# A decoder layer on eight cores: rstd by Ln and Exp on ScalarE, zero fills as ScalarE copies, and a new order of steps

## The chip, the cores and the metric

The kernel runs on the eight cores of one Trainium2 chip. Each core takes four of the 32 batch items (B = 4) and works on them alone. The time is the device time of the slowest core in microseconds (us), as a median over runs. A core has TensorE (PE in the profile), VectorE (DVE), ScalarE (ACT), GpSimd (POOL) and SyncE (SP), which issues DMAs.

## The reference

A decoder layer on 128 tokens of 128 features, 16 heads of 8 features: x gets causal self-attention over a window of 32, then cross-attention to a context, then a quantised feed-forward part.

```python
x = x + self_attention(layernorm(x), gamma, beta, W_qkv, W_out)   # a second layernorm and a residual inside
x = x + cross_attention(layernorm(x), ctx, ctx)
x = x + ffn(layernorm(x), w_gate, w_up, w_down)

layernorm(x) = (x - mean) / sqrt(var + 1e-5)
self:  qkv = xn @ W_qkv.T; softmax(q k / sqrt(8), where 0 <= row - col <= 32); @ v; @ W_out.T
cross: softmax(q ctx / sqrt(8)) @ ctx
ffn:   g = quant(x) @ ternary(w_gate).T; u = quant(x) @ ternary(w_up).T
       h = relu(g)**2 * u;   quant(h) @ ternary(w_down).T
quant(x): scale = 127 / max(max|x|, 1e-5); round(x * scale) / scale
```

## The kernel before

The program is one list of steps per engine. `ORDER_TEXT` holds words such as `s1.0.2@2345`: step s1, part 0, item 2, in PSUM banks 2, 3, 4 and 5. Each engine takes from this one list, in its order, the steps that are its own (`run`), and waits on semaphores for what it needs; so an engine that waits holds all that stands behind it. The wait for a bank to come free follows from the list too.

Steps, in the order in which an item goes through them:

- sstats, spow, z (DVE, POOL, DVE): mean and variance of x, 1/sqrt of it, the normalised x. The items are taken in three groups: item 0, item 1, items 2 and 3. sbase (POOL) makes the residual.
- zT, xn, k0 or kp, qp, v (PE, ACT, then PE): transpose, gamma and beta, and the projections to keys, queries and values. Item 0's keys are spread over four head slots by sk1 (DVE, straight from PSUM), those of items 1 to 3 go by ktake (ACT) and sk2 (POOL). vtake, qtake (ACT) take values and queries out of PSUM.
- s1, smax, snT, sntake, sneg, s2 (PE, DVE, PE, ACT, PE, PE): first scores with the mask, of which smax takes the maxima; these are transposed and subtracted (sneg) from the second scores s2, which have keys down the partitions. The mask is added by PE: 16 matmuls from `seen` (L579) ahead of the 16 of the scores (L592).
- sexp, spv, stake, sOT, snorm, sOn, sonT, sP, x1: exponentials (ACT), products with the values (PE), the turn back and the division by the sum (DVE), W_out (PE), and the residual (DVE).
- xstats, xpow, xq, cT, c1, cmax, c2, cnT, cneg, cexp, cpv, cOT, cnorm, x2: the same for the cross-attention, with c_k1 made by ck1 (POOL) and c_v by cv (POOL). xpow is POOL's; the last item's sum is lx2, on DVE.
- fstats, fpow, centre, fmax, great, inv, fac, fprod, shift, xqT, gate, up, relu, square, gated, hmax, hgreat, hinv, hfac, hshift, hT, dn, yscale, y, store: the feed-forward part. great, inv and fac are DVE operations on one column that make the quantisation factor; hgreat, hinv, hfac the same for the hidden layer; fprod is five one-column operations on POOL.

wsum, wmean and wround round the weights; warm is a matmul of zeros that nothing reads. s_v and c_v, the values between zeros, get zeros and ones by POOL memsets (`fill`, L331 to L333).

## Time and profile before

| what | value |
|---|---|
| median of 3 runs | 71.43 us (70.88 to 71.49) |
| the profiled execution | 70.36 us |
| its span on the slowest core (core 5) | 68.5 us, so 1.9 us lie around it |
| spans of the eight cores | 68.0 to 68.5 us |
| busy: PE, DVE, ACT, POOL | 55.3, 46.2, 38.9, 35.9 us |

The rows below are of core 5, where nothing else is said. "Idle before" in a row is the time in which that engine did nothing ahead of it, and the arrow names what ended the wait. PEld is the weight load that goes ahead of a matmul. An f32 matmul stands as two entries, so 16 of them read x32.

### The profile page before, as it was taken

To read this page: it belongs to the slowest core of one execution; us is meant where nothing else is said; L and a number is where in the kernel's file an instruction comes from. 1 tells how busy PE (TensorE), PEld (TensorE's weight loads), DVE (VectorE), ACT (ScalarE), POOL (GpSimd) and SP (SyncE) were. 2 spreads that over 40 slices of the span, in tenths; PEclk is the share of its full clock that TensorE was granted. 3 is DMA by queue.
4 is the path that set the end of the run, shared out by engine and by line. 5 is a ranking of instruction groups with operands and counts; after the bars stand their busy time and mean duration, and the time that the engine had idled before them with its cause. 6 is when DMAs were issued, how large, how long until landed. Compare 5 with 4: busy or idle time off the path is not lost.

```text
span 68.5 us, 2594 instructions; the slowest of 8 cores (68.0 to 68.5 us)
## 1 busy us (share of the span) xinstructions
PE 55.3 (81%) x1052; PEld 34.3 (50%) x1052; DVE 46.2 (67%) x130; ACT 38.9 (57%) x76; POOL 35.9 (52%) x101
## 2 busy tenths in 40 slices
...
PEclk9999999999999999999999999999999999999655
...
DMA packets 2091, 2.25 MB, mean 33 GB/s; under 512 B 160, under 2 KB 1824, under 8 KB 2080
## 3 DMA queue, kind: packets, MB, share of 16 engines
q1 hardware_dynamic: 2080, 2.10, 11.4%
q8 instruction: 8, 0.13, 0.7%
...
## 4 chain that ended last, share of the span: by engine, by line
PE 38%; DVE 23%; POOL 17%; ACT 10%; issue 8%; DVEq 0%; POOLq 0%
PE psum L671 8%; DVE c_neg L872 5%; PE psum L609 5%; PE psum L628 3%; PE psum L619 3%; POOL s_rstd L368 3%; POOL s_rstd L358 3%; ACT hidden L534 3%; ACT hidden L542 2%; PE psum L779 2%; PE psum L684 2%; PE psum L592 2%; DVE hidden L956 2%; PE psum L788 2%; DVE s_neg L872 2%
## 5 line engine op out<-in xcount | busy, mean ns | idle before, releaser
L872 DVE TENSOR_REDUCE c_neg<-psum 128x8 bf16<-128x1024 f32 x8 | 9.4, 1218 | 1.9 <-PE psum L619 1.9
L498 ACT ACTIVATE s_exp<-psum 128x1024 f32<-128x1024 f32 x8 | 8.1, 1034 | 1.9 <-PE psum L648 1.9
L498 ACT ACTIVATE c_exp<-psum 128x1024 f32<-128x1024 f32 x8 | 7.7, 1017 | 0.7 <-PE psum L648 0.7
L872 DVE TENSOR_REDUCE s_neg<-psum 128x8 bf16<-128x512 f32 x8 | 5.1, 685 | 1.9 <-PE psum L592 1.9
L671 PE MATMUL psum<-c_exp,c_v 128*32 128x128 f32 x128 | 5.2, 278 | 0.7 <-ACT c_exp L498 0.5
L671 PEld LDWEIGHTS psum<-c_exp,c_v 128*32 128x32 f32 x128 | 3.1, 109 | 4.3 <-ACT c_exp L498 3.4
L348 POOL TENSOR_SCALAR c_var<-c_mv 128x1 f32<-128x1 f32 x4 | 0.8, 191 | 8.0 <-DVE c_mv L844 7.9
L619 PE MATMUL psum<-c_k,c_q 32*128 32x512 f32 x32 | 4.6, 637 | 0.3 <-DVE c_o L885 0.2
L671 PE MATMUL psum<-s_exp,s_v 128*32 128x128 f32 x128 | 4.7, 277 | 0.1
L628 PE MATMUL psum<-c_q,c_k 32*128 32x128 f32 x128 | 4.7, 283 | 0.0
L609 PE MATMUL psum<-s_q,s_k 32*128 32x128 f32 x128 | 4.7, 283 | 0.0
L693 PE MATMUL psum<-zeros 128*128 128x512 bf16 x13 | 4.7, 455 | 0.0
L779 PE MATMUL psum<-ident,hidden 128*128 128x128 f32 x16 | 2.9, 307 | 2.2 <-ACT hidden L542 2.2
L895 DVE TENSOR_TENSOR x<-psum,base 128x128 f32<-128x128 f32 x4 | 1.1, 284 | 5.1 <-PE psum L739 5.1
L609 PEld LDWEIGHTS psum<-s_q,s_k 32*128 32x128 f32 x128 | 3.9, 186 | 0.9 <-issue 0.9
L628 PEld LDWEIGHTS psum<-c_q,c_k 32*128 32x128 f32 x128 | 3.9, 186 | 0.8 <-DVE c_neg L872 0.8
L458 ACT ACTIVATE xnT<-psum,w 128x128 f32<-128x128 f32 (+1 forms) x3 | 1.5, 493 | 4.7 <-PE psum L701 4.7
L505 ACT COPY s_oT<-psum 128x256 f32<-128x256 f32 x4 | 1.5, 372 | 4.6 <-PE psum L671 4.6
L671 PEld LDWEIGHTS psum<-s_exp,s_v 128*32 128x32 f32 x128 | 3.2, 109 | 1.7 <-ACT s_exp L498 1.0
L592 PE MATMUL psum<-s_k,s_q 32*32 32x256 f32 x128 | 3.8, 445 | 0.3 <-POOL s_k L386 0.3
L779 PEld LDWEIGHTS psum<-ident,hidden 128*128 128x128 f32 x16 | 1.8, 150 | 3.4 <-issue 2.3
L436 POOL TENSOR_TENSOR x<-c_o,x 128x128 f32<-128x128 f32 x3 | 1.4, 453 | 3.7 <-DVE c_o L885 3.7
...
## 6 DMA issues: line engine op xcount, KB each, us to landing
w<-in_w_second SPq DMA_DIRECT2D x1, 832.0 KB, 7.5
...
```

Source lines behind the costliest of these rows:

```text
L358: G.tensor_tensor(s_rstd[:, 0, items], s_var[:, 0, items], minus_half[:, 0:len(each_of(p))], ALU.pow)\
L368: G.tensor_tensor(s_rstd[:, 1, items], s_var[:, 1, items], minus_half[:, 0:len(each_of(p))], ALU.pow)\
L498: nc.scalar.activation(exp[:, g % EXPS, 2 * half:2 * half + 2, :], two_banks(scores, g, half), ACT.Exp, scale=SCALE).then_inc(emptied[scor ...
L534: nc.scalar.activation(hidden[:, g, :], hidden[:, g, :], ACT.Square).then_inc(h_squared, 1)
L592: last = mm(bank("s1", g, i)[by_head(c, BLOCK), 0:HPC * SEEN], s_q[rows, queries], s_k1[rows, g, :, first:first + SEEN], start=False, stop ...
L609: mm(bank("s2", g, i)[:, by_head(j, S)], s_k1[rows, g, j, :], s_q[rows, token(g)], start=False, stop=False, skip_group_check=True)
L619: last = mm(bank("c1", g, i), c_q[rows, g, :], c_k1[rows, :, token(g)], start=True, stop=True, skip_group_check=True)
L628: mm(bank("c2", g, i)[:, by_head(j, S)], c_k1[rows, j, token(g)], c_q[rows, g, :], start=(j == 0), stop=False, skip_group_check=True)
L671: last = mm(to[VC * two:VC * (two + 1), by_head(i, S)], v[:, g].rearrange("p h c -> p (h c)")[:, first:first + VC], exp[:, g % EXPS, 2 * i ...
L693: mm(bank("warm", i), zeros[:, 0:128], zeros[:], start=True, stop=True, skip_group_check=True)
L779: last = tr(bank("hT", g)[:, at], hidden[:, g, at], ident[:])
L872: V.tensor_reduce(neg[:, g, 2 * half:2 * half + 2, 0:HPC], two_banks(name, g, half)[:, :, 0:HPC * width] .rearrange("p i (j k) -> p i j k" ...
```

## The change

- The first layernorm's 1/sqrt is made on ScalarE, as Exp(-0.5 Ln(v)); POOL keeps the one of the residual (sbase).
- ScalarE writes the zeros of s_v and c_v by copies from a tile of zeros; POOL writes the ones alone. ScalarE also issues two DMAs (w_first, which SP issued second, and ctx_t, which SP issued fifth) and one table load by hand, all ahead of the copies.
- Item 1's keys go the way of item 0's: sk1 on DVE from PSUM (`EARLY = 2`).
- The mask of the first scores is 4 matmuls of 128 columns and 4 of 32, for 16 of 32.
- The limit of the quantisation is a constant in fac, and hfac takes the limit from f_small; great and hgreat leave DVE, and their operations go to POOL, into fprod (six operations) and yscale (two).
- The last item's sum x2 also gives its own total, from which centre takes the mean, so that it doesn't wait for fstats.
- The order is new, with 20 warm matmuls for 13.

ScalarE at the start of the program, before (ACT_TABLE_LOAD is a table load, L485 takes the mask out of PSUM, L458 is xn, L464 qtake):

```order
L451 ACT_TABLE_LOAD
L451 ACTIVATE table_scrap<-minus_half 128x1
L485 CAST seen<-psum 128x224
L458 ACTIVATE xnT<-psum,w1 128x128
L464 COPY s_q<-psum 128x128
```

These five are now preceded and partly replaced. ScalarE at the start, now (L451 and L453 are sfill and cfill, L463 and L466 the Ln and Exp of spow, L500 the mask, L473 xn):

```order
L441 DMA w1<-in_w_first 128x386
L442 DMA c_kT<-in_ctx_t 128x512
L444 ACT_TABLE_LOAD
L451 CAST s_v<-zeros 128x68x9
L453 CAST s_v<-zeros 128x4x9
L451 CAST c_v<-zeros 128x68x9
L453 CAST c_v<-zeros 128x4x9
L463 ACTIVATE s_var<-s_mv,eps_s 128x1
L466 ACTIVATE s_rstd<-s_var 128x1
L500 CAST seen<-psum 128x224
L473 ACTIVATE xnT<-psum,w1 128x128
```

ScalarE's Ln and Exp for item 0 stand behind two DMAs, the load and four copies. VectorE in the same place, from z of item 0 on, before (sstats is BN_STATS and BN_AGGR, sk1 the TENSOR_TENSOR on s_k1):

```order
L858 TENSOR_SCALAR z<-x_in,s_mv,s_rstd 128x128
L850 BN_STATS s_bn<-x_in 128x6
L853 BN_AGGR s_mv<-s_bn 128x2
L864 TENSOR_TENSOR s_k1<-psum,of_slot 128x512
L850 BN_STATS s_bn<-x_in 128x6 x2
L853 BN_AGGR s_mv<-s_bn 128x2 x2
L858 TENSOR_SCALAR z<-x_in,s_mv,s_rstd 128x128
```

Item 0's sk1 stands behind the statistics of item 1 alone. VectorE from z of item 0 on, now (L872 and L875 are sstats, L880 z, L886 sk1):

```order
L880 TENSOR_SCALAR z<-x_in,s_mv,s_rstd 128x128
L872 BN_STATS s_bn<-x_in 128x6
L875 BN_AGGR s_mv<-s_bn 128x2
L872 BN_STATS s_bn<-x_in 128x6 x2
L875 BN_AGGR s_mv<-s_bn 128x2 x2
L880 TENSOR_SCALAR z<-x_in,s_mv,s_rstd 128x128
L886 TENSOR_TENSOR s_k1<-psum,of_slot 128x512
```

All the statistics, and z of item 1, now stand ahead of item 0's sk1. TensorE in the self-attention, from item 1's first scores on, before (L579 is the mask and L592 the first scores, L671 spv, L684 sOT, L637 a turn of maxima, L718 a value projection, L732 sOn, L603 the mask of the second scores):

```order
L592 MATMUL psum<-s_k1,s_q 32x256 x16
L671 MATMUL psum<-s_exp,s_v 32x128 x16
L579 MATMUL psum<-seen,ident_4 32x256 x16
L592 MATMUL psum<-s_k1,s_q 32x256 x16
L579 MATMUL psum<-seen,ident_4 32x256 x16
L592 MATMUL psum<-s_k1,s_q 32x256 x16
L684 MATMUL psum<-ident,s_oT 128x128 x2
L637 MATMUL psum<-ident_b,s_neg 128x128 x2
L718 MATMUL psum<-w1,xnT 128x128 x3
L732 MATMUL psum<-ident,s_o 128x128
L603 MATMUL psum<-seen,ident_4 32x512 x16
```

The first scores of items 1, 2 and 3 stand before any second scores of these items. TensorE from the same first scores on, now (L592 and L598 are the mask, L611 the first scores, L690 spv, L622 and L628 the second scores with their mask, L656 a turn of maxima, L703 sOT, L667 the subtraction):

```order
L611 MATMUL psum<-s_k1,s_q 32x256 x16
L690 MATMUL psum<-s_exp,s_v 32x128 x16
L592 MATMUL psum<-seen,unit 128x256 x4
L598 MATMUL psum<-seen,ident_4 32x256 x4
L611 MATMUL psum<-s_k1,s_q 32x256 x16
L622 MATMUL psum<-seen,ident_4 32x512 x16
L628 MATMUL psum<-s_q,s_k1 128x128 x16
L656 MATMUL psum<-ident_b,s_neg 128x128
L703 MATMUL psum<-ident,s_oT 128x128 x2
L656 MATMUL psum<-ident_b,s_neg 128x128
L667 MATMUL psum<-s_negT,ident_4 128x128 x16
L622 MATMUL psum<-seen,ident_4 32x512 x16
```

Item 1's second scores now stand where item 3's first scores stood, and the three value projections have gone ahead of this stretch. VectorE at the last item's quantisation, before (L912 is lx2, L842 and L844 fstats, L923 centre, L956 item 1's gated, L927 fmax, L934 great, L939 inv, L943 fac, L949 lshift):

```order
L912 TENSOR_TENSOR x2<-c_o,x1 128x128
L842 BN_STATS f_bn<-x2 128x6
L844 BN_AGGR f_mv<-f_bn 128x2
L923 TENSOR_SCALAR xc<-x2,f_mv 128x128
L956 TENSOR_TENSOR hidden<-hidden,psum 128x512
L927 TENSOR_REDUCE f_small<-xc 128x1
L934 TENSOR_SCALAR f_small<-f_small,f_rstd 128x1
L939 RECIPROCAL f_small<-f_small 128x1
L943 TENSOR_SCALAR f_small<-f_small,f_rstd 128x1
L949 TENSOR_SCALAR xr<-xc,f_small 128x128
```

Statistics and item 1's gated stand within the chain from lx2 to lshift. VectorE in the same place, now (L934 is lx2, L947 centre, L955 fmax, L960 inv, L864 and L866 fstats, L966 fac, L972 lshift, L989 hinv and L994 hfac of item 0):

```order
L934 SCALAR_TENSOR_TENSOR x2,f_small<-c_o,x1 128x128
L989 RECIPROCAL h_small<-h_small 128x1
L947 SCALAR_TENSOR_TENSOR xc<-f_small,x2 128x128
L955 TENSOR_REDUCE f_small<-xc 128x1
L994 TENSOR_SCALAR h_small<-h_small,f_small 128x1
L960 RECIPROCAL f_small<-f_small 128x1
L864 BN_STATS f_bn<-x2 128x6
L866 BN_AGGR f_mv<-f_bn 128x2
L966 TENSOR_SCALAR f_small<-f_small 128x1
L972 TENSOR_SCALAR xr<-xc,f_small 128x128
```

The statistics have moved behind the reciprocal, great and item 1's gated are out of the row, and two one-column operations of item 0's hidden layer have come in. The diff, cut to its core:

```diff
+EARLY = 2
 ORDER_TEXT = """
-qp.0.0@1 sbase.2.0 sk1.0.0 v.0.0@2 qtake.0.0 spow.0.1 vtake.0.0 sstats.0.2 s1.0.0@6701 sbase.0.1 z.0.1 s2.0.0@4523
...
+warm.6.0@7 sbase.2.0 xn.0.0 sstats.0.1 qp.0.0@0 sstats.0.2 spow.0.1 sbase.0.1 k0.0.0@1 qtake.0.0 v.0.0@2 z.0.1
...
             sp.dma_start(x_in[:, 0:GROUPS[0][1], :], x_v[:, 0:GROUPS[0][1], :]).then_inc(x_first, 16)
-            sp.dma_start(w1[:], w_first).then_inc(w1_in, 16)
             sp.dma_start(x_in[:, GROUPS[0][1]:B, :], x_v[:, GROUPS[0][1]:B, :]).then_inc(x_others, 16)
             sp.dma_start(w2[:], w_second).then_inc(w2_in, 16)
-            sp.dma_start(c_kT[:], ctx_t).then_inc(kT_in, 16)
...
             def fq(g, i):
                 sm, at = f_small[:, g], g * N_FSCALED
+                pool.wait_ge(f_maxed, g + 1)
+                pool.wait_ge(f_powed, g + 1)
+                G.tensor_scalar(sm[:, 0:1], sm[:, 8:9], f_rstd[:, g, 0:1], EPS, ALU.mult, ALU.max).then_inc(f_great, 1)
                 pool.wait_ge(f_great, g + 1)
...
         @block.scalar
         def _(act):
-            act.wait_ge(half_set, 1)
-            nc.scalar.activation(table_scrap[:], minus_half[:, 0:1], ACT.Exp).then_inc(table_in, 1)
+            act.dma_start(w1[:], w_first).then_inc(w1_in, 16)
+            act.dma_start(c_kT[:], ctx_t).then_inc(kT_in, 16)
+            nc.scalar.preload_act_table_set("natural_log_exp_and_others")
+            def surround(v, signal):
+                def step(g, i):
+                    if i == 0:
+                        act.wait_ge(zeros_set, 1)
+                        nc.scalar.copy(v[:].rearrange("p b h c -> p (b h) c")[:, :, VALUES:2 * VALUES],
+                                       zeros[:, 0:1].unsqueeze(2).to_broadcast([128, B * (H + 1), VALUES])).then_inc(signal, 1)
+                        nc.scalar.copy(v[:, :, H, 0:VALUES],
+                                       zeros[:, 0:1].unsqueeze(2).to_broadcast([128, B, VALUES])).then_inc(signal, 1)
+                return step
+            def spow(p, i):
+                items = items_of(p)
+                if p == 0:
+                    act.wait_ge(eps_set, 2)
+                act.wait_ge(s_stats, N_STATS * GROUPS[p][1])
+                nc.scalar.activation(s_var[:, 0, items], s_mv[:, items, 1], ACT.Ln, bias=eps_s[:, 0:1], scale=1.0 + EPS)\
+                    .then_inc(s_powed, 1)
+                act.wait_ge(s_powed, 2 * p + 1)
+                nc.scalar.activation(s_rstd[:, 0, items], s_var[:, 0, items], ACT.Exp, scale=-0.5).then_inc(s_powed, 1)
...
             def s_first(g, i):
-                    for c in range(BLOCKS):
-                        first = BAND if c else BAND + BLOCK
-                        mm(bank("s1", g, i)[by_head(c, BLOCK), 0:HPC * SEEN], ident_4[rows, :],
+                    mm(bank("s1", g, i)[:, 0:HPC * SEEN], unit[rows, :],
...
             def last_x2(g, i):
-                V.tensor_tensor(x2[:, g, :], c_o[:, g, :], x1[:, g, :], ALU.add).then_inc(last_c_summed, 1)
+                V.scalar_tensor_tensor(out=x2[:, g, :], in0=c_o[:, g, :], scalar=1.0, in1=x1[:, g, :], op0=ALU.mult,
+                                       op1=ALU.add, accum_out=f_small[:, g, 9:10]).then_inc(last_c_summed, 1)
...
             def factor(g, i):
                 dve.wait_ge(f_inverse, g + 1)
-                V.tensor_scalar(f_small[:, g, 2:3], f_small[:, g, 1:2], f_rstd[:, g, 0:1], 127.0, ALU.mult, ALU.mult)\
+                V.tensor_scalar(f_small[:, g, 2:3], f_small[:, g, 1:2], 127.0, 127.0 * EPS ** -1.5, ALU.mult, ALU.min)\
```

## Rows read from the trace of the kernel before

**Rows 1.** Spans of two cores, with their mean granted TensorE clock.

```profile
core 1: 68.0 us, clock 1.000
core 5: 68.5 us, clock 0.966
```

**Rows 2.** Stretches: length; busy (count) of PE, PEld, DVE, ACT, POOL; clock; DMA.

```profile
0.00:14.66 14.66, 10.19 (x154) 6.36 (x155) 9.29 (x29) 6.18 (x15) 12.12 (x42) 1.00 0.48 126
14.66:30.57 15.91, 15.25 (x439) 10.52 (x440) 7.34 (x19) 8.57 (x18) 11.88 (x19) 1.00 0.01 4
30.57:50.33 19.76, 18.72 (x361) 11.55 (x361) 16.02 (x39) 11.82 (x24) 5.90 (x18) 1.00 0.01 3
50.33:66.56 16.23, 11.11 (x101) 5.90 (x100) 13.50 (x46) 12.33 (x21) 6.04 (x23) 0.92 0.04 12
```

**Rows 3.** Chain that ended last, in part: start, length, what.

```profile
13.51 1.01 POOL s_k L386
...
14.66 0.73 PE psum L592 x32
...
19.08 0.82 PE psum L718 x6
```

**Rows 4.** Timeline of PE: start, length, engine, line, operation, [idle before].

```profile
18.87 0.22 PE L637 MATMUL psum<-ident_b,s_neg 128*128 128x128 bf16 x1 [0.20 <-DVE s_neg L872]
...
30.34 0.30 PE L732 MATMUL psum<-ident,s_o 128*128 128x128 f32 x1 [0.40 <-DVE s_o L885]
...
42.73 0.64 PE L671 MATMUL psum<-c_exp,c_v 128*32 128x128 f32 x16 [0.18 <-ACT c_exp L498]
```

**Rows 5.** Timeline of the start, all engines.

```profile
0.72 1.28 ACT L451 ACT_TABLE_LOAD   x1 [0.72 <-PEq L1026]
1.63 0.42 SPq L303 DMA_DIRECT2D x_in<-in_x  x1
2.02 0.20 ACT L451 ACTIVATE table_scrap<-minus_half 128x1 f32<-128x1 f32 x1
2.10 0.48 SPq L304 DMA_DIRECT2D w<-in_w_second  x1
4.56 0.35 DVE L858 TENSOR_SCALAR z<-x_in,s_mv,s_rstd 128x128 f32<-128x128 f32 x1 [0.96 <-POOL s_rstd L358]
5.78 0.29 DVE L850 BATCH_NORM_STATS2 s_bn<-x_in 128x6 f32<-128x128 f32 x1 [0.87 <-DMA x_in<-in_x]
6.16 1.19 PE L710 MATMUL psum<-xnT,w 128*128 128x128 f32 x4 [0.23 <-ACT xnT L458]
7.04 0.69 DVE L864 TENSOR_TENSOR s_k<-psum,of_slot 128x512 f32<-128x512 f32 x1 [0.75 <-PE psum L710]
7.97 1.40 PE L592 MATMUL psum<-s_k,s_q 32*32 32x256 f32 x32
12.53 1.04 ACT L498 ACTIVATE s_exp<-psum 128x1024 f32<-128x1024 f32 x1
13.85 0.41 ACT L464 COPY s_q<-psum 128x256 f32<-128x256 f32 x1
```

**Rows 6.** Timeline, one ScalarE operation on 512 elements.

```profile
49.35 0.63 ACT L534 ACTIVATE hidden<-hidden 128x512 f32<-128x512 f32 x1
```

**Rows 7.** DMA issues: size, time from issue to landing.

```profile
w<-in_w_second SPq DMA_DIRECT2D x1, 832.0 KB, 7.5
```

**Rows 8.** Timeline of DVE at the last item's quantisation.

```profile
56.23 0.67 DVE L956 TENSOR_TENSOR hidden<-hidden,psum 128x512 f32<-128x512 f32 x1
...
57.20 0.21 DVE L934 TENSOR_SCALAR f_small<-f_small,f_rstd 128x1 f32<-128x1 f32 x1
```

**Rows 9.** The last y: first of core 1, then of core 5.

```profile
65.68 0.35 DVE L990 SCALAR_TENSOR_TENSOR y_out<-psum,h_small,x 128x128 f32<-128x128 f32 x1 [0.56 <-PE psum L788]
...
66.21 0.35 DVE L990 SCALAR_TENSOR_TENSOR y_out<-psum,h_small,x 128x128 f32<-128x128 f32 x1 [0.68 <-PE psum L788]
```

**Rows 10.** The page's row of TensorE's granted clock, 40 slices of the span.

```profile
PEclk9999999999999999999999999999999999999655
```

More of the change, by code:

```diff
@@ L68 @@
-cnorm.0.2 shift.0.1 cneg.0.3 gated.0.0 xqT.0.1@7 cexp.0.3 warm.4.0@6 x2.0.2 warm.5.0@6 hmax.0.0 cexp.1.3 cpv.0.3@6
-fstats.0.2 centre.0.2 fpow.0.2 xqtake.0.1 fmax.0.2 cpv.1.3 hgreat.0.0 hinv.0.0 yscale.0.0 gate.0.1@7 great.0.2
-ctake.0.3 up.0.1@0 inv.0.2 fprod.0.2 relu.0.1 fac.0.2 cOT.0.3@1 hfac.0.0 warm.6.0@6 hshift.0.0 cnorm.0.3 warm.7.0@6
-lx2.0.3 square.0.1 fstats.0.3 hT.0.0@1 shift.0.2 centre.0.3 fpow.0.3 htake.0.0 gated.0.1 xqT.0.2@7 xqtake.0.2 fmax.0.3
-dn.0.0@1 great.0.3 gate.0.2@0 inv.0.3 fprod.0.3 up.0.2@7 fac.0.3 relu.0.2 lshift.0.3 hmax.0.1 xqT.0.3@6 square.0.2
@@ L73 @@
-warm.8.0@5 warm.9.0@5 hgreat.0.1 xqtake.0.3 gated.0.2 yscale.0.1 gate.0.3@0 up.0.3@6 hmax.0.2 relu.0.3 warm.10.0@7
-warm.11.0@7 hgreat.0.2 square.0.3 warm.12.0@7 hinv.0.1 yscale.0.2 hinv.0.2 hfac.0.1 gated.0.3 hshift.0.1 hfac.0.2
-hmax.0.3 hshift.0.2 hT.0.1@0 hgreat.0.3 htake.0.1 hinv.0.3 yscale.0.3 hT.0.2@6 hfac.0.3 hshift.0.3 dn.0.1@0 htake.0.2
-y.0.0 hT.0.3@7 y.0.1 store.0.0 dn.0.2@6 store.0.1 htake.0.3 y.0.2 store.0.2 dn.0.3@7 y.0.3 store.0.3
+const.0.0 warm.0.0@7 negs.0.0 fill.0.0 warm.1.0@7 slots.0.0 sfill.0.0 warm.2.0@7 slots.1.0 const.1.0 warm.3.0@7
```

157 lines of the change are left out of this document (80 added, 77 removed).

## Prediction

> **What bounds the kernel now.** I read the spans first. They differ by 0.5 us between core 1 and core 5, and so does the mean granted clock [rows 1]. Core 5 decides the time, so all that follows is read there.
>
> Second, the table by stretches, cut where the chain of waits passes from one kind of work to another [rows 2]. The reader is to see which engine is nearly full in each. Up to 14.66 us TensorE is busy for 10.19 us, so 4.5 us of it are idle. From there to the first cross-attention scores (30.57) it is busy for 15.25 of 15.91 us; in the cross-attention (to 50.33) for 18.72 of 19.76; in the feed-forward tail for only 11.11 of 16.23, where VectorE (13.50) and ScalarE (12.33) are the fuller ones.
>
> Third, the chain that ended last. The first scores of item 1 start at 14.66, 0.14 us after POOL has spread that item's keys (13.51 + 1.01) [rows 3]. Then the chain stays nearly always on TensorE. What it does not get is idle time before a turn of maxima (0.20) and before an output turn (0.40) [rows 4]: these two are 0.6 of the 0.66 us that this stretch has idle.
>
> The execution shown took 70.36 us and its last y ended at 66.56 [rows 9], so 3.8 us come after it or lie around the span. I take these as unchanged. The sum is a shift of that end, and I put the same shift on the median of the runs, 71.43, which stands 1.1 us above the execution shown.
>
> **The change, part by part.**
>
> *a. The front.* ScalarE starts at 0.72 [rows 5]. It issues two DMAs; SyncE's issues stand 0.47 apart (1.63 to 2.10), so the table load starts near 0.72 + 0.94 = 1.66 and ends 1.28 later, at 2.94 [rows 5]. Then four fills. No row shows a copy with a broadcast source. A ScalarE operation on one element a row takes 0.20 [rows 5] and one on 512 takes 0.63 [rows 6], so an element costs 0.43 / 511 = 0.84 ns. A fill of 68 x 9 = 612 is 0.71 and one of 36 is 0.23; twice both is 1.88. Neighbours overlap a little, so ScalarE is free at about 4.6. (Ends: 4.3 if each overlaps its neighbour by 0.17; 5.6 if the broadcast doubles an element's cost on the long ones, 1.0 more.) Ln and Exp are one column, 0.20 each, so z starts near 5.05, where it started at 4.56 [rows 5]: **+0.5**. The keys are now projected behind the queries; the two projections took 1.19 [rows 5], so half of that, **+0.5**, goes on too. VectorE's sk1, 0.69, then starts near 8.0 where it was at 7.04, and item 0's first scores near 8.9 where they were at 7.97 [rows 5].
>
> Against this: those scores took 1.40 there, and the same 32 took 0.73 for item 1 [rows 3, 5]. The granted clock reads 1.00 for that whole stretch [rows 2], so it does not say why. The warm matmuls now start as soon as `zeros` is set, and I take it that the scores then run at the later duration: **-0.67**. If not, this stays at 0. The rest of item 0's way to its exponentials was 12.53 - 7.97 = 4.56 [rows 5]; without the 0.67, and without 0.45 that I let go for item 1's projections standing in it (a guess, with 0 for its end), they start near 12.4.
>
> From there to item 1's first scores: an exponential of 1.04, the take of items 2 and 3's keys and one of queries (0.41 each [rows 5]), 0.2 of overlap off, and 0.35 for TensorE, the 0.14 to its start [rows 3] and a mask put at 0.2: together 2.0. Now it is 14.66 - 12.53 = 2.13. POOL's spreading of item 1's keys is no longer in it, since VectorE does it from PSUM. So the front gives 12.4 + 2.0 = 14.4: **a = -0.3**, with ends -0.8 (fills nearly free) and +0.9 (the scores stay slow and half of the 1.0 comes on top). The three value projections are moved into this stretch, at nothing, because TensorE has 4.5 us idle there; without that cover they'd cost their 0.82 again [rows 3].
>
> *b. Self-attention, item 1's first scores to the first cross-attention scores.* Out of it go the three value projections, 0.82 [rows 3], and one output turn, 0.30 [rows 4]: -1.12, on an engine that is full. Idle time of 0.66: the 0.20 goes, since item 1's second scores now stand where TensorE waited for maxima, and the 0.40 goes, since the turn that waited stands behind c1 of item 0. What is late next is the last item's maxima, as its first scores now come later: I give back half, +0.3. **b = -1.45**, ends -1.8 and -1.0. The new mask is eight matmuls for sixteen; its cost I put at nothing, since the mask stands where the engine waited for keys or banks.
>
> *c. Cross-attention.* The output turn comes in here: +0.30. c1 of item 2 now stands ahead of the subtraction of item 1, which waits for VectorE's maxima. TensorE's waits here are of the size of 0.18 [rows 4]; I take two more, +0.4. **c = +0.7**, ends +0.2 and +1.3, the upper one if it becomes as much idle again as the stretch has (19.76 - 18.72 = 1.04 [rows 2]). Gate, up and a turn of item 0 go from here to the tail, where TensorE has 5 us idle; what this stretch is shorter by, the tail begins with, so I count it in neither.
>
> *d. Tail.* In the chain from the last item's x2 to its quantised value stand item 1's gated (0.67) and great (0.21, 0.25 from start to start) [rows 8]. Both leave it; the statistics only change places. In come two one-column operations of item 0, +0.4 by the 0.21 [rows 8]. **d = -0.5**, ends 0 and -0.9. POOL makes great now, beside it: nobody but its own products waits for it, and those are wanted only after the hidden layer's maximum.
>
> *e. Clock.* At the end the granted clock falls to five and six tenths [rows 10], and the last y stands at 66.21 on core 5 and 65.68 on core 1 [rows 9], whose mean clock is 1.000 [rows 1]. Six warm matmuls now stand behind the third item's up projection and more in the end. I take half the difference, **e = -0.25**, ends 0 and -0.53.
>
> Sum: -0.3 - 1.45 + 0.7 - 0.5 - 0.25 = **-1.8**: 68.6 against the 70.36 of the execution shown, and **69.6 us** against the median. Its own range is 68.8 to 70.4.
>
> **Rivals.**
>
> *The order gives its idle time back* (chance 0.20). Term b keeps only its work (-1.12) and c is at its upper end (+1.3): -0.3 - 1.12 + 1.3 - 0.5 - 0.25 = -0.9, so 70.5. For it: both attentions are nearly full, so whatever is taken out early meets the maxima of VectorE (16.02 of 19.76 [rows 2]). Against it: 0.82 of b is work that has gone.
>
> *More than forecast* (0.09). Front, self-attention and clock at their good ends: -0.8 - 1.8 + 0.7 - 0.5 - 0.53 = -2.9, so 68.5.
>
> *The table load holds ScalarE longer* (0.04). The Exp behind the load in the profile started at 2.02, and 0.72 + 1.28 = 2.00 [rows 5]: nothing lies between. If something did, as long again as a load (1.28), the fills and with them z would be later by that much: -1.8 + 1.3 = -0.5, so 70.9. The Trainium skill ("ScalarE: Activation LUTs", What ACT_TABLE_LOAD costs) says this: a load of about 1283 ns and then a drain of about 1380 ns. By that rule the sum would be -0.4. The trace agrees on the load and shows no drain behind it. That the change would need further loads, with Ln beside Exp, is excluded by the order: one load stands in it.
>
> *Slower: the other items' x comes late* (0.09). VectorE now has the statistics of items 1 to 3 and z of item 1 ahead of item 0's sk1. If x lands at L, sk1 starts no earlier than L plus three pairs of statistics (0.29 and about 0.2 each) and a z of 0.35, L + 1.8. Before, x had landed by 5.78 [rows 5]. sk1 is due at 8.0, so up to L = 6.2 nothing is lost, and at L = 8.0 the whole gain is gone. ctx_t, which was issued behind everything else needed here, now starts on another engine at once, and shares the way with x. If x came only with w_second, 2.10 + 7.5 = 9.6 [rows 5, 7], sk1 would start at 11.4: +3.4 - 1.8 = +1.6, so 73.0. For it: the front has no other cover. Against it: x is issued one place earlier on SyncE, and is a quarter of w_second (192 KB, three items of 128 x 128 x 4 bytes, against 832 [rows 7]). The Trainium skill ("DMA: Bandwidth & Descriptors", Issuing engines are not separate DMA queues) says that DMAs of different engines run on the same 16 DMA engines and interleave; no row before shows two engines issuing.
>
> The forecast itself has 0.58.
>
> **How the numbers follow.** The likeliest is 69.6. Below 68.4 lies part of the larger gain, above 71.0 the late x; so 68.4 to 71.0. About 1%, 0.7 us, is what a measurement of this kernel can tell from no change. Faster by that is below 70.7: forecast 0.54, first rival 0.13, more than forecast 0.09, table 0.01: 0.77. Slower is the late x but for its mild cases, with what else I can't name: 0.09. The rest is 0.14.
>
> **What would show it.** In the changed profile: ScalarE's Ln near 4.6 and z near 5.05; first scores at 8.9, 0.7 long (1.4 shows that the warm matmuls did nothing); statistics of items 1 to 3 starting before 6.2; exponentials at 12.4, item 1's scores at 14.4, c1 of item 0 near 28.8, the last subtraction of the cross-attention near 49, the last y ended near 64.8. A busy TensorE of over 18.9 us between c1 and that subtraction with idle time over 1.5 speaks for the first rival. The forecast is wrong if the statistics wait for x beyond 7 us, or if the end still shows five tenths of the clock and waits as long.

## The result and the profile after

The changed kernel takes 72.32 us (median of 4 runs, 71.94 to 72.63) against 71.18 for the kernel before: 1.016 times as long, interval 1.008 to 1.024. (Some runs of a kernel take over 1.5% longer than its fastest; the ratios here and below leave them out, the medians do not.) 69.6 was forecast, with 68.4 to 71.0 for its range: it is slower, and the forecast was wrong. What differs most from before is the spread of the cores. Before, they lay within 0.5 us [rows 1]; now they lie between 67.0 and 70.2. Two of them, with their mean granted clock:

```profile
core 5: 67.0 us, clock 1.000
core 6: 70.2 us, clock 1.000
```

Core 5 is 1.5 us faster than it was. Core 6 decides the time. The prediction was worked out on core 5, and there the last y ends at 65.02 for 66.56, 1.54 earlier for the 1.8 of the forecast; by the terms below, that agreement is luck. The table by stretches of core 6, cut at the same places as [rows 2] (item 1's first scores, c1 of item 0, the last subtraction, the last y; columns as there):

```profile
0.00:18.78 18.78, 14.65 (x147) 8.92 (x151) 9.59 (x32) 8.78 (x24) 10.87 (x36) 1.00 0.36 99
18.78:33.63 14.85, 14.17 (x424) 9.80 (x421) 7.49 (x19) 7.39 (x16) 8.66 (x14) 1.00 0.02 4
33.63:52.82 19.19, 17.43 (x356) 11.41 (x360) 14.56 (x31) 11.59 (x23) 5.29 (x16) 1.00 0.01 3
52.82:68.21 15.39, 12.13 (x116) 6.30 (x106) 13.33 (x46) 13.14 (x23) 9.30 (x33) 1.00 0.04 12
```

The front of core 5 in the same table:

```profile
0.00:15.72 15.72, 12.93 (x148) 7.45 (x152) 9.58 (x32) 8.84 (x24) 10.77 (x36) 1.00 0.43 118
```

Against [rows 2], the three later stretches are shorter: 15.91 to 14.85, 19.76 to 19.19, 16.23 to 15.39, together 2.5 us. They are the same on core 5 to about 0.1 us. All of the loss, and all of the spread, is in the front: 14.66 before, 18.78 now on core 6 and 15.72 on core 5.

What happens there on core 6, first by the transfers (size, time from issue to landing), then by the timeline of its front:

```profile
c_kT<-in_ctx_t ACTq DMA_DIRECT2D x1, 256.0 KB, 6.6
...
x_in<-in_x SPq DMA_DIRECT2D x1, 192.0 KB, 7.0
```

```profile
1.64 1.28 ACT L444 ACT_TABLE_LOAD   x1 [1.64 <-PEq L1043]
...
2.94 0.74 ACT L451 CAST s_v<-zeros 128x612 f32<-128x612 bf16 x1
...
4.49 0.29 ACT L463 ACTIVATE s_var<-s_mv,eps_s 128x1 f32<-128x1 f32 x1
...
5.05 0.35 DVE L880 TENSOR_SCALAR z<-x_in,s_mv,s_rstd 128x128 f32<-128x128 f32 x1 [0.66 <-ACT s_rstd L466]
...
5.55 0.45 PE L720 MATMUL psum<-ident,z 128*128 128x128 f32 x1 [1.23 <-DVE z L880]
...
8.14 0.29 DVE L872 BATCH_NORM_STATS2 s_bn<-x_in 128x6 f32<-128x128 f32 x1 [2.73 <-DMA x_in<-in_x]
...
9.51 0.69 DVE L886 TENSOR_TENSOR s_k<-psum,of_slot 128x512 f32<-128x512 f32 x1
9.64 0.47 PE L720 MATMUL psum<-ident,z 128*128 128x128 f32 x1 [1.37 <-DVE z L880]
...
10.62 1.45 PE L611 MATMUL psum<-s_k,s_q 32*32 32x256 f32 x32
...
12.49 2.09 PE L628 MATMUL psum<-s_q,s_k 32*128 32x128 f32 x32
...
16.74 1.13 PE L729 MATMUL psum<-xnT,w 128*128 128x256 f32 x4
```

ScalarE's Ln and z of item 0 stand where the prediction put them (4.6 and 5.05). But x of items 1 to 3, which had landed by 5.78 [rows 5], is there at 8.14 only; its transfer takes 7.0 us. VectorE waits 2.73 us for it, with item 0's sk1 behind it, and TensorE, which had waited 1.23 us for the z of item 0, waits 1.37 us for that of item 1. Then TensorE does the 32 second scores of item 0 in 2.09 us; at its full rate they take 1.17 to 1.19, as on core 5 below. The same places on core 5, where x came earlier:

```profile
6.00 0.29 DVE L872 BATCH_NORM_STATS2 s_bn<-x_in 128x6 f32<-128x128 f32 x1 [0.66 <-DMA x_in<-in_x]
...
7.90 0.69 DVE L886 TENSOR_TENSOR s_k<-psum,of_slot 128x512 f32<-128x512 f32 x1 [0.44 <-PE psum L729]
...
9.02 1.45 PE L611 MATMUL psum<-s_k,s_q 32*32 32x256 f32 x32
...
10.90 1.19 PE L628 MATMUL psum<-s_q,s_k 32*128 32x128 f32 x32
```

So two losses part core 6 from core 5: sk1 is 1.6 us later (9.51 for 7.90), and up to item 1's first scores TensorE loses another 1.5, 0.9 of it in the second scores. Core 1 has the second loss alone: its x came at 6.53 and its sk1 at 7.91, and yet its second scores took 2.09 and its last y ended 1.9 us after that of core 5. The first x is later too: its statistics start at 2.9 to 4.1 us over the cores, where they started at 2.5 to 2.9 before. Here that stays mostly hidden, since z waits for ScalarE's fills (z at 5.00 to 5.22).

### The profile page after: what moved, and what is told of

Its sections match the earlier page's. It is cut to its first block, busy times and chain, and to the rows that moved or that the text cites. A ratio compares the mean times of both kernels' runs of the same rounds, so it can differ in the third digit from the quotient of the medians.

```text
span 70.2 us, 2551 instructions; the slowest of 8 cores (67.0 to 70.2 us)
## 1 busy us (share of the span) xinstructions
PE 58.4 (83%) x1027; PEld 36.4 (52%) x1027; DVE 45.0 (64%) x126; ACT 40.9 (58%) x84; POOL 34.1 (49%) x98
## 3 DMA queue, kind: packets, MB, share of 16 engines
q1 hardware_dynamic: 1792, 1.64, 7.8%
## 4 chain that ended last, share of the span: by engine, by line
PE 54%; ACT 19%; DMA 10%; DVE 9%; issue 5%; SPq 1%; DVEq 0%
DMA x_in<-in_x 10%; PE psum L690 9%; PE psum L628 8%; PE psum L638 5%; PE psum L647 5%; PE psum L611 4%; ACT c_exp L513 4%; DVE c_neg L894 3%; ACT hidden L544 3%; PE psum L729 3%; PE psum L703 3%; ACT s_exp L513 3%; PE psum L622 2%; ACT hidden L549 2%; PE psum L667 2%
## 5 line engine op out<-in xcount | busy, mean ns | idle before, releaser
L712 PE MATMUL psum<-zeros 128*128 128x512 bf16 x20 | 7.0, 466 | 1.2 <-DVE zeros L823 1.2
L505 ACT CAST s_negT<-psum 128x128 bf16<-128x128 f32 x4 | 1.1, 266 | 10.0 <-PE psum L656 9.9
L628 PE MATMUL psum<-s_q,s_k 32*128 32x128 f32 x128 | 5.6, 321 | 0.0
L628 PEld LDWEIGHTS psum<-s_q,s_k 32*128 32x128 f32 x128 | 4.7, 220 | 1.2 <-issue 1.2
L690 PE MATMUL psum<-c_exp,c_v 128*32 128x128 f32 x128 | 4.5, 276 | 1.0 <-ACT c_exp L513 1.0
L690 PE MATMUL psum<-s_exp,s_v 128*32 128x128 f32 x128 | 4.7, 277 | 0.2 <-ACT s_exp L513 0.2
L690 PEld LDWEIGHTS psum<-c_exp,c_v 128*32 128x32 f32 x128 | 3.2, 109 | 2.9 <-ACT c_exp L513 1.9
L905 DVE RECIPROCAL s_rs<-psum 128x16 f32<-128x16 f32 x4 | 1.0, 250 | 4.9 <-PE psum L703 4.9
L690 PEld LDWEIGHTS psum<-s_exp,s_v 128*32 128x32 f32 x128 | 3.1, 109 | 2.0 <-ACT s_exp L513 1.2
L611 PE MATMUL psum<-s_k,s_q 32*32 32x256 f32 x128 | 4.1, 444 | 0.0
L729 PE MATMUL psum<-xnT,w 128*128 128x128 f32 (+1 forms) x12 | 3.7, 438 | 0.2 <-ACT xnT L473 0.2
L720 PE MATMUL psum<-ident,z 128*128 128x128 f32 x4 | 1.6, 441 | 2.6 <-DVE z L880 2.6
L712 PEld LDWEIGHTS psum<-zeros 128*128 128x128 bf16 x20 | 2.0, 109 | 3.1 <-DVE zeros L823 1.2
```

Of the source, the lines that this page charges most:

```text
L611: last = mm(bank("s1", g, i)[by_head(c, BLOCK), 0:HPC * SEEN], s_q[rows, queries], s_k1[rows, g, :, first:first + SEEN], start=False, stop ...
L628: mm(bank("s2", g, i)[:, by_head(j, S)], s_k1[rows, g, j, :], s_q[rows, token(g)], start=False, stop=False, skip_group_check=True)
L690: last = mm(to[VC * two:VC * (two + 1), by_head(i, S)], v[:, g].rearrange("p h c -> p (h c)")[:, first:first + VC], exp[:, g % EXPS, 2 * i ...
L712: mm(bank("warm", i), zeros[:, 0:128], zeros[:], start=True, stop=True, skip_group_check=True)
L720: last = tr(bank("zT", p)[:, t * S:(t + 1) * S], z[:, g, :], ident[:])
L729: mm(bank(step, p)[:, 0:len(each_of(p)) * S], weights, xnT[:, tokens_of(p)], start=True, stop=True, skip_group_check=True).then_inc(filled ...
```

## The experiments

Theory A was that x comes late since ctx_t, now issued at once from a second engine, shares the way with it. Theory B was that the new front and TensorE's slow beginning lose the time whatever x does. A table of all runs, the starts taken from the timeline of the eight cores (us; x others: first statistics of item 1; front: start of item 1's first scores). The tail, in the text below, goes from the last subtraction to the end of the last y.

| kernel | median | ratio to before (interval) | x others | second scores take | front |
|---|---|---|---|---|---|
| before | 71.18 | | 5.7 to 6.6 | 1.2 to 1.4 | 14.6 to 14.7 |
| the change | 72.32 | 1.016 (1.008 to 1.024) | 6.0 to 8.3 | 1.2 to 2.1 | 15.7 to 18.8 |
| e1 | 70.67 | 0.996 (0.991 to 1.001) | 5.7 to 7.0 | 1.2 to 2.1 | 14.0 to 17.6 |
| e2 | 70.16 | 0.988 (0.982 to 0.995) | 4.8 to 5.9 | 1.7 to 2.1 | 15.1 to 17.2 |
| e3 | 72.67 | 1.025 (1.017 to 1.033) | 9.6 (core 1) | 1.2 to 2.1 | 16.4 to 19.5 |
| e4 | 72.96 | 1.020 (1.007 to 1.033) | 5.9 to 8.1 | 1.2 to 2.1 | 14.7 to 16.9 |
| e5 | 68.98 | 0.968 (0.961 to 0.976) | 4.8 to 5.7 | 1.17 | 13.9 to 16.2 |
| e6 | 69.96 | 0.982 (0.977 to 0.988) | 4.8 to 5.5 | 1.2 to 2.1 | 15.0 to 16.5 |
| e7 | 71.47 | 1.001 (0.996 to 1.005) | 4.8 to 5.7 | 1.2 to 2.1 | 14.9 to 16.4 |
| e9 | 71.37 | 0.980 (0.973 to 0.986) | 5.6 to 9.0 | 1.17, 1.88 | 14.2 to 18.7 |
| e10 | 69.32 | 0.962 (0.952 to 0.973) | 4.8 to 5.4 | 1.17 | 13.8 to 14.6 |
| e11 | 69.34 | 0.972 (0.966 to 0.979) | 5.1 to 6.4 | 1.17 | 15.0 to 16.9 |
| e12 | 67.79 | 0.950 (0.944 to 0.956) | 4.5 to 5.8 | 1.17 | 13.6 to 14.7 |

e8 gave 72.16 (70.69 to 72.72) and no ratio; it is read by its tail, below. The ratio of e9 rests on its two lowest runs of ten, those of e4 and e10 on the two lowest of four.

**e1, all transfers back on SyncE.**

```diff
-            act.dma_start(w1[:], w_first)
-            act.dma_start(c_kT[:], ctx_t)
+            sp.dma_start(w1[:], w_first)          # second, as before
+            sp.dma_start(c_kT[:], ctx_t)          # fifth, as before
```

> The changed kernel with all six input transfers back on SyncE, in the order of the kernel before; ScalarE issues none. Theory A (late x: ctx_t, started at once from a second engine, takes bandwidth from the x of items 1 to 3, which landed at 8.1 us on the slowest core for 5.8 before): x lands at 5.7 to 6.6 on all cores, item 0's sk1 starts by 7.3, and the time is 68.8 to 70.2. Theory B (the loss is in the new front order and in TensorE's slow beginning, whatever x does): x lands early all the same, but the time stays at 71.3 to 72.6, as TensorE's second scores of item 0 still take 1.7 to 2.1 us on some cores.

The time fell by 1.65 us, to 70.67, between the two forecasts. A holds in part, but x came at up to 7.0 us and sk1 as late as 8.37 (core 0), where A said 6.6 and 7.3. Core 2 (x at 5.65, first scores in 0.85 us) had its last y at 63.25, earlier than any core of the kernel before; core 4 (x at 5.85) had its second scores in 2.09 us and its last y at 65.49. B's slow beginning is there as well.

**e2, ctx_t alone back on SyncE, behind w_second.**

```diff
-            act.dma_start(c_kT[:], ctx_t)
+            sp.dma_start(c_kT[:], ctx_t)          # behind w2
```

> The changed kernel with ctx_t alone back on SyncE, behind w_second; w_first stays on ScalarE. Theory A in its narrow form (it is ctx_t that x shares the way with): x lands by 6.5, time 69.0 to 70.5. If w_first beside x is enough to make it late, x lands at 7 or later and the time is above 71.3. Theory B: 71.3 to 72.6 with x early.

This names the transfer. With w_first still on ScalarE, x of the other items takes 3.0 us for 7.0 on core 6 (2.9 to 4.2 over the cores, for 4.8 to 7.2) and has landed by 4.8 to 5.9. Core 6 of this kernel, the transfer and then the timeline, and last the first x on core 3:

```profile
x_in<-in_x SPq DMA_DIRECT2D x1, 192.0 KB, 3.0
```

```profile
1.15 1.28 ACT L444 ACT_TABLE_LOAD   x1 [1.15 <-PEq L1043]
...
4.50 0.35 DVE L880 TENSOR_SCALAR z<-x_in,s_mv,s_rstd 128x128 f32<-128x128 f32 x1 [0.67 <-ACT s_rstd L466]
4.76 0.29 DVE L872 BATCH_NORM_STATS2 s_bn<-x_in 128x6 f32<-128x128 f32 x1
...
7.40 0.69 DVE L886 TENSOR_TENSOR s_k<-psum,of_slot 128x512 f32<-128x512 f32 x1 [0.61 <-PE psum L729]
...
8.52 1.45 PE L611 MATMUL psum<-s_k,s_q 32*32 32x256 f32 x32
...
10.40 2.09 PE L628 MATMUL psum<-s_q,s_k 32*128 32x128 f32 x32
```

```profile
4.45 0.29 DVE L872 BATCH_NORM_STATS2 s_bn<-x_in 128x6 f32<-128x128 f32 x1 [1.69 <-DMA x_in<-in_x]
```

VectorE no longer waits for the x of items 1 to 3. The edit does a second thing: with one issue less ahead of it, the table load starts at 1.15 for 1.64, and z of item 0 stands at 4.50 for 5.05 on core 6. And the first x is still late, at 3.25 to 4.45 for 2.7 in e1: that goes with w_first. The slowest core, core 3, is the one with the latest first x. TensorE still takes 1.45 and 2.09 us for scores that take 0.85 and 1.17 at the full rate (e5).

**e4, the kernel before with this one part of the change.**

```diff
-            sp.dma_start(w1[:], w_first)
-            sp.dma_start(c_kT[:], ctx_t)
+            act.dma_start(w1[:], w_first)         # both ahead of the table load
+            act.dma_start(c_kT[:], ctx_t)
```

> The kernel before with one part of the change alone: w_first and ctx_t issued by ScalarE. Theory A: x of items 1 to 3 lands at 6.5 to 8.3, by core, and since item 0's sk1 stands behind item 1's statistics there too, it starts at up to 8.7 for 7.04; time 71.8 to 73.0 for the 71.2 before. Theory B: 70.9 to 71.5, no change.

A's numbers came: 2.0% slower, with x at 5.9 to 8.1. Core 4, on VectorE:

```profile
8.14 0.29 DVE L850 BATCH_NORM_STATS2 s_bn<-x_in 128x6 f32<-128x128 f32 x1 [2.73 <-DMA x_in<-in_x]
...
8.56 0.68 DVE L864 TENSOR_TENSOR s_k<-psum,of_slot 128x512 f32<-128x512 f32 x1
```

sk1 starts 1.5 us later than in [rows 5], behind the late x, in a kernel in which only the two issues have moved. With e2, which parts ctx_t from w_first, that settles A. The 2.0% are not ctx_t's alone: the first x is late here too (3.1 to 3.9), and z of item 0 stands at 5.06 on core 4 for 4.56.

**e3, item 0 freed of the others.**

```diff
-xn.0.0 sstats.0.1 qp.0.0@0 sstats.0.2 spow.0.1 ... k0.0.0@1 qtake.0.0 v.0.0@2 z.0.1 ... sk1.0.0 zT.0.1@3
+xn.0.0 qp.0.0@0 k0.0.0@1 qtake.0.0 v.0.0@2 sk1.0.0 vtake.0.0 sstats.0.1 spow.0.1 ... s2.0.0@4523 zT.0.1@6
```

> The changed kernel with transfers as they are, but with item 0's steps freed of item 1's: qtake and sk1 of item 0 ahead of the statistics and the Ln and Exp of items 1 to 3, and the turn of item 1's z behind item 0's scores. Theory A with the chain through these queues: x still lands at 7 to 8.3, but item 0's first scores start at 8.9 to 9.1 on every core (10.6 on the slowest before), and the time falls by 0.5 to 1.5, to 70.8 to 71.8; not by all of it, since item 1 still waits for x. If the late x costs through item 1 alone, 72.0 to 72.6.

A miss for the first form of A; the time stands at the end of the second form's 72.0 to 72.6. Item 0's scores did start at 9.03 on core 0, but the time is no better than the change's. The wait moved to item 1: its projections stand behind a later turn, TensorE stays at half rate through them, and item 1's first scores come at 19.54. A row of that stretch:

```profile
16.67 2.01 PE L729 MATMUL psum<-xnT,w 128*128 128x256 f32 x4
```

The same four took 1.13 on core 6 of e2. In this kernel the statistics stand behind sk1, so x's landing is seen on core 1 alone, where they wait for it until 9.62.

**e5, TensorE kept at work in the front.**

```diff
-... seentake.0.0 z.0.0 sbase.1.0 zT.0.0@0 warm.6.0@7 ... v.0.0@2 z.0.1 ... zT.0.1@3 vtake.0.0
+... seentake.0.0 warm.20.0@7 warm.21.0@7 z.0.0 sbase.1.0 zT.0.0@0 warm.6.0@7 warm.22.0@7 ...
+... v.0.0@2 warm.23.0@7 warm.24.0@7 z.0.1 ... zT.0.1@3 warm.25.0@7 vtake.0.0
```

> The kernel e2_ctx_last (70.2 us) with six more warm matmuls in the front: two ahead of item 0's turn, one behind it, two ahead of item 1's turn and one behind that, where TensorE stood idle 0.2 to 0.7 us at a time. Theory C (TensorE runs its first 9 to 16 us at half its rate because it stands idle again and again between the first warm matmuls and item 0's scores; an unbroken beginning brings the full rate earlier): item 0's second scores take 1.17 us on nearly all cores (1.66 to 2.09 in e2), item 1's first scores start 1.0 to 1.8 earlier, time 68.4 to 69.3. Theory D (the full rate comes when it comes, whatever TensorE does): the second scores stay at 1.7 to 2.1, the added matmuls only delay, time 70.2 to 71.0.

Six matmuls of zeros, on top of e2, bring 1.2 us: 68.98. Core 6 (the projections to keys and queries, the first scores, the second):

```profile
6.65 0.68 PE L729 MATMUL psum<-xnT,w 128*128 128x128 f32 x4
...
8.50 0.85 PE L611 MATMUL psum<-s_k,s_q 32*32 32x256 f32 x31
...
9.63 1.17 PE L628 MATMUL psum<-s_q,s_k 32*128 32x128 f32 x32
```

The full rate is there at 6.65, where these projections took 1.19 in the change; so it is on five of the cores, while on the others they take 1.02 to 1.19. On all eight the first scores take 0.85 and the second 1.17. Theory C holds: what TensorE does at 3 to 8 us sets when its full rate comes. The slowest core is core 2, whose first x came at 4.29.

**e6, without the four earliest warm matmuls.**

```diff
-const.0.0 warm.0.0@7 negs.0.0 fill.0.0 warm.1.0@7 ... warm.2.0@7 slots.1.0 const.1.0 warm.3.0@7
+const.0.0 negs.0.0 fill.0.0 ... slots.1.0 const.1.0
```

> e2_ctx_last without the four warm matmuls ahead of the mask (TensorE idle until 3.0 us). Theory C in the form that what counts is an unbroken stretch of work: the early four are followed by idle time and bring nothing, second scores as in e2, time 69.8 to 70.6. If what counts is any work early on, the full rate comes later still: 70.8 to 71.5. If the early ones do harm: below 69.8.

69.96 against 70.16 in e2, and the second scores still take 1.8 to 2.1 on five cores. Followed by idle time, the early four bring nothing; they don't seem to harm either.

**e7, the value projections back in the self-attention.**

```diff
-v.0.1@7 sneg.0.0 ... vtake.0.1 ... v.0.2@6 ... vtake.0.2 ... s1.0.2@2345 sk2.0.3 stake.0.0 s2.0.1@6701
+sneg.0.0 ... s1.0.2@2345 v.0.1@6 sk2.0.3 stake.0.0 vtake.0.1 v.0.2@7 vtake.0.2 s2.0.1@6701
```

> e2_ctx_last with the value projections of items 1 to 3 moved from the front back into the self-attention, behind item 2's first scores. The prediction's step (they are hidden in the front, and cost 0.82 in the self-attention): item 1's first scores start at the same time, the stretch from there to c1 of item 0 is 15.6 for 14.8, time 70.7 to 71.2. Its rival (TensorE is already the bound in the front where they stand, so they were never hidden): the scores start about 0.8 earlier and the stretch is 0.8 longer, time 69.8 to 70.6.

The stretch from item 1's first scores to c1 is 16.29 on every core for 14.73 to 14.91 in e2, so some 1.5 and not 0.8 longer. The stretch and the mask of item 1's second scores, on core 0:

```profile
15.96:32.25 16.29, 15.05 (x431) 10.41 (x427) 7.94 (x21) 7.77 (x17) 8.64 (x14) 1.00 0.01 4
```

```profile
20.38 0.44 PE L622 MATMUL psum<-seen,ident 32*32 32x512 bf16 x16 [0.56 <-DVE s_neg L894]
```

Besides the projections' own time, TensorE stands idle 0.56 us behind them, ahead of item 1's second scores. The row names VectorE's maxima, which ended last; but the banks that these scores need are those that ScalarE takes the values from (until 20.23) and those of item 1's own maxima, done by 18.3. The front gives back only 0.3: with second scores of 1.17 on both, item 1's first scores follow the start of item 0's second scores after 4.49 us on core 1 here and after 4.80 on core 0 of e5. The step "hidden in the front" is right but for that 0.3.

**e8, without the warm matmuls of the tail.** All of warm.7 to warm.19 are taken out of e2.

> e2_ctx_last without the thirteen warm matmuls of the tail. The prediction's term e (they hold the clock up): the granted clock falls on most cores in the last 8 us, the stretch from the last subtraction to the last y is 15.9 to 17 for 15.38, time 70.6 to 71.8. Rival (they do nothing): 15.3 to 15.5, time 69.9 to 70.4.

The stretch of the tail on core 0, and the page's row of the granted clock (core 6):

```profile
50.72:67.36 16.64, 10.83 (x102) 6.70 (x92) 13.33 (x46) 13.14 (x23) 9.30 (x33) 0.80 0.04 11
```

```profile
PEclk9999755589999999999999999999999855555555
```

The tail takes 16.6 to 17.4 us for 15.38 in e2, and the clock is at five tenths to the end. In all four runs the mean granted clock of the cores is between 0.85 and 0.95, where e2 has 0.95 to 1.00. So the warm matmuls do hold the clock up, as step e has it. But this is what all thirteen hold off; the kernel before had nine of them in its tail, and what the four more are worth, e8 doesn't show.

**e9, the change with e5's six matmuls and nothing else.** The diff is that of e5, on the changed kernel.

> The changed kernel with the six added warm matmuls of e5_busy_front and nothing else: ctx_t still starts from ScalarE at once, so x of items 1 to 3 still lands at 6 to 8.3 us, by core. It parts the two losses. If TensorE's half rate is a loss of its own, next to the late x: item 0's second scores take 1.17 us on most cores, item 1's first scores start at 14.2 to 16.6, time 69.8 to 70.9 (e5 69.0, the change 72.3). If the late x is the whole cause of the half rate, and six matmuls can't fill a wait of that length: the second scores stay at 1.7 to 2.1 on the cores with late x, time 71.3 to 72.4.

By its rows it parts the two, in favour of a loss of its own; the median, 71.37, lies in the other theory's range, as one core with a very late x sets the time. On seven cores the second scores take 1.17, with x at up to 8.03; core 3 alone, with x at 8.99, has them in 1.88. TensorE on core 0 and then on core 3 (turn of item 1's z and second scores; on core 3 the projections ahead of them as well), and last a stretch of core 3, with the clock after POOL's column:

```profile
9.48 0.33 PE L720 MATMUL psum<-ident,z 128*128 128x128 f32 x1 [1.40 <-DVE z L880]
...
11.47 1.17 PE L628 MATMUL psum<-s_q,s_k 32*128 32x128 f32 x32
```

```profile
6.65 0.68 PE L729 MATMUL psum<-xnT,w 128*128 128x128 f32 x4
...
10.50 0.33 PE L720 MATMUL psum<-ident,z 128*128 128x128 f32 x1 [2.51 <-DVE z L880]
...
13.23 1.88 PE L628 MATMUL psum<-s_q,s_k 32*128 32x128 f32 x32
```

```profile
11.00:15.00 4.00, 3.94 (x89) 2.79 (x88) 2.63 (x6) 0.32 (x1) 3.53 (x9) 0.57 0.02 6
```

After 1.40 us idle TensorE is still at its full rate; after 2.51 it does the turn at that rate and then falls, to a mean of 0.57 from 11 to 15 us. Item 1's first scores start at 16.3 on core 0 (x at 7.97), for 18.78 on core 6 of the change (x at 8.14): with the 0.2 us between the two x taken off, the half rate was worth some 2.3 there. Its runs lie between 69.67 and 72.95; that x comes late by a different amount in each is likely, but only one execution's trace is there.

**e10, item 1's gated back in the last item's chain.**

```diff
-warm.11.0@7 fstats.0.3 ... lshift.0.3 gated.0.1 square.0.2
+warm.11.0@7 gated.0.1 fstats.0.3 ... lshift.0.3 square.0.2
```

> e5_busy_front with item 1's gated moved back into the last item's chain on VectorE (behind the reciprocal). The prediction's term d (the chain on VectorE sets the end, and gated's 0.67 in it counts in full): the tail is 16.05 us for 15.38, time 69.5 to 69.9. Rival, from the trace of e5 (the last item's value is turned by 55.55, but ScalarE, busy without a gap, takes it only at 55.89, so 0.34 of it is hidden): tail 15.6 to 15.8, time 69.2 to 69.5. If ScalarE alone sets the tail: no change, 68.7 to 69.1.

The tail is 15.8 for 15.4 on every core: 0.39 of gated's 0.69. The times (69.32 for 68.98) are too spread to tell 0.4. The tail on core 0 in e10, and ScalarE on core 0, in e5 and then in e10:

```profile
48.37:64.15 15.78, 11.95 (x116) 6.29 (x105) 13.39 (x46) 13.25 (x23) 9.31 (x33) 1.00 0.04 11
```

```profile
55.78 0.62 ACT L549 ACTIVATE hidden<-hidden 128x512 f32<-128x512 f32 x1
56.30 0.35 ACT L539 ACTIVATE xqT<-psum,minus_round 128x128 bf16<-128x128 f32 x1
```

```profile
56.85 0.37 ACT L539 ACTIVATE xqT<-psum,minus_round 128x128 bf16<-128x128 f32 x1 [0.28 <-PE psum L772]
```

In e5 ScalarE takes the last item's turned value without idle time before it, so VectorE's chain had slack; in e10 it waits.

**e11, 1/sqrt back on POOL.** Based on e5, code shortened; for item 0, POOL takes it ahead of the residual's.

```diff
-            nc.scalar.activation(s_var..., ACT.Ln, ...) ; nc.scalar.activation(s_rstd..., ACT.Exp, scale=-0.5)
+            G.tensor_scalar(s_var..., ALU.mult, ALU.add) ; G.tensor_tensor(s_rstd..., minus_half..., ALU.pow)
```

> e5_busy_front with 1/sqrt of the first layernorm back on POOL (add and pow), the zero fills staying on ScalarE. If the Ln and Exp on ScalarE are worth something of their own (POOL's pow takes 0.56 and stands in a row with the residual's): z of item 1 and of items 2 and 3 come 0.3 to 1 later, time 69.4 to 70.0. Rival (POOL without its fills has room for both, and ScalarE is freed of six operations): z of item 0 within 0.1, item 1's first scores within 0.3, time 68.5 to 69.3.

69.34 against e5's 68.98, between the two bounds, which does not decide it. Core by core it does: z of item 0 follows the first statistics after 1.48 us for 1.17 in e5's core 6, where ScalarE waits for them, and item 1's first scores follow z of item 0 after 10.2 for 9.4 to 9.8 (core 0 here; cores 6 and 0 of e5). So the Ln and Exp are worth 0.3 us ahead of z and 0.4 to 0.8 behind it. In both kernels the slowest core is one whose first x came late, which blurs the time.

**e12, the table load ahead of the issue of w_first.** Based on e5.

```diff
-            act.dma_start(w1[:], w_first).then_inc(w1_in, 16)
             nc.scalar.preload_act_table_set("natural_log_exp_and_others")
+            act.dma_start(w1[:], w_first).then_inc(w1_in, 16)
```

> e5_busy_front with the issue of w_first behind the table load on ScalarE, 1.3 us later. In e5 the slowest core had its first x at 4.29 us for 3.4 on the others, and its whole front 2 us later. If w_first beside it made it late: first x by 3.5 on all cores, spans of the slowest core 65.5 to 66.2 for 67.5, time 67.9 to 68.6. Rival (w_first then lands too late for xn, or delays x of items 1 to 3): no better than 68.7.

The expectation read e5 a little wrong: its other cores had their first x at 3.0 to 4.1, not at 3.4. 67.79, the best of all: 5.0% faster than the kernel before (4.4 to 5.6). But not for the reason expected. Core 0 (load, issue, z of item 0), then the first x on core 1:

```profile
0.72 1.28 ACT L442 ACT_TABLE_LOAD   x1 [0.72 <-PEq L1043]
...
0.75 0.39 ACTq L444 DMA_DIRECT2D w<-in_w_first  x1
...
4.40 0.35 DVE L880 TENSOR_SCALAR z<-x_in,s_mv,s_rstd 128x128 f32<-128x128 f32 x1 [0.66 <-ACT s_rstd L466]
```

```profile
4.31 0.29 DVE L872 BATCH_NORM_STATS2 s_bn<-x_in 128x6 f32<-128x128 f32 x1 [1.54 <-DMA x_in<-in_x]
```

The issue does not wait for the load: it goes out at 0.75, while the load runs. So w_first is as early as in e5, and a first x still comes at 4.31 on core 1, again the slowest core. What the edit does change is that the load starts at 0.72 and not behind the issue at 1.15, and the fills with it. The last y ends 0.5 earlier on the mean of the cores (63.3 for 63.8), and item 0's projections run at the full rate on all eight cores, for five in e5. Whether the earlier load brings that, and the 1.5 by which the slowest core is better than e5's, or where x landed in this execution, stays open. So does what w_first on SyncE would bring with the six matmuls: no run has both.

## Why the prediction was wrong

**a. The front: the step that failed.** -0.3 was forecast, within -0.8 and +0.9; it is +4.1 on core 6 and +1.1 on core 5. Its ScalarE and VectorE terms were right to 0.1 us: Ln at 4.49, z at 5.05, and on core 5 sk1 at 7.90 and the scores at 9.02 (8.0 and 8.9 forecast). Two things were not, and they are the step that failed.

First, x was taken to land as before. That it comes late was the rival with 0.09, with its cause (ctx_t on a second engine) and its threshold named; at L = 8.14 the rule "sk1 at L + 1.8" gives 9.94, and 9.51 was measured, since statistics overlap. e2 and e4 show the cause. A chance of 0.09 was too small for the one transfer that the diff moves ahead of another that the front waits for. The Trainium skill's "DMA: Bandwidth & Descriptors" (Issuing engines are not separate DMA queues) says that transfers of different engines interleave on the same 16 DMA engines; the traces agree now, with 7.0 us for x beside ctx_t and 3.0 without (core 6 of the change and of e2).

Second, the earlier warm matmuls were taken to give the full rate to item 0's scores (-0.67). The scores took 1.45 (0.85 at the full rate, e5), and on core 6 the half rate lasted up to 16 us, where on core 5 of the kernel before it had ended by 9.5. The prediction counted that something is issued early, and not that TensorE then waits: 1.23 us for z of item 0 and 1.37 for z of item 1 on core 6. e6 shows that the early four bring nothing, e5 that the gaps do the harm. As terms, by the mean start of item 1's first scores over the cores: 17.4 in the change, 16.1 without the late x (e2), 14.5 without the gaps as well (e5), 14.0 in e12; before, 14.6. So the half rate is 1.6. The 1.4 of e2 are the late x and the earlier table load together. Of the late x alone the change itself has a measure: item 0's first scores start at 9.8 on the mean of the cores and at 9.02 on the cores where x was in time, 0.8 apart (1.6 on core 6). With both losses gone the front gains 0.2 to 0.7. That is near the -0.3 of the forecast, but by other means: e5 and e12 have one issue less on ScalarE, up to 0.5 at z, and six matmuls more.

**b. Self-attention.** -1.45 forecast, -1.1 measured on core 6 and -1.2 on core 5, within its ends. But only the work left, as forecast (-1.12); the idle time, forecast 0.3 shorter, is 0.68 for 0.66. The three projections are worth more than the 0.82, some 1.5 (e7).

**c. Cross-attention.** +0.7 forecast, -0.6 measured, outside its ends. The idle time did grow by 0.7 (19.76 - 18.72 before, 19.19 - 17.43 now); but TensorE's work fell by 1.3, since gate, up and a turn left, which the prediction counted in neither stretch. It took the tail to begin with what this stretch is shorter by, and the tail did not grow. On core 5 this cancels the miss in the front (1.3 too high here, 1.4 too low there), so that the sum there is nearly right.

**d and e. Tail.** -0.75 forecast; 16.23 to 15.39 is -0.84, with 1.0 more of TensorE's work in it. The kernel before parts the two terms. On cores 0, 1, 2 and 6, whose mean clock was 0.99 to 1.00, its tail took 15.72; on cores 4, 5 and 7, with 0.96 to 0.97, it took 16.2 to 16.4. Core 1:

```profile
50.31:66.03 15.72, 10.51 (x101) 5.39 (x100) 13.50 (x46) 12.32 (x21) 6.03 (x23) 1.00 0.03 10
```

Now it takes 15.4 on all eight. So d is -0.34 for -0.5, and e on core 5 is -0.5 for -0.25, the whole difference and not half of it: two misses that cancel. In d, gated is worth 0.39 and not 0.67, since ScalarE was busy up to where it takes the last item's value (e10). In e, five warm matmuls stand behind the third item's up projection, not six.

Of the rivals, the late x came true, and cost more than its price, because TensorE's rate went with it. "The order gives its idle time back" came half true: b kept only its work, and c's idle time rose to 1.76, over the 1.5 named as its sign, but with 17.43 of work and not 18.9. The table load's drain did not come: the load ran from 1.64 to 2.92 and the first fill started at 2.94.
